# A fused graph-network, mixer and expert kernel: weight and bias loads issued earlier, and small steps of VectorE, ScalarE and GpSimd reordered

### What is the reference?

```python
w = einsum('rb,bio->rio', att, basis)        # 30 bases of 512x512 into 2 relations, for each of 2 layers
msg_r = (sigmoid(x[src] @ gate_w[r]) * x[src]) @ w[r]
gnn = segment_sum(msg of the edge's type, dst) + x @ root + bias

k, q, v = split(ln(xn) @ Wkqv + bkqv)
kp, qp = exp(k @ w.T - |k|^2/2)/16, exp(q @ w.T - |q|^2/2)/16
y = v + (qp @ (v.T @ kp).T / D) @ Wo + bo
mix = y + gelu(ln(y) @ W1 + b1) @ W2 + b2

x = x + gnn + mix
out = x + shared(ln(x)) + routed_1(ln(x)) + routed_2(ln(x))
```

### Which lines change?

- The load of the piece "k" is issued after part 7 of the bases instead of after part 11, and the six bias rows (each a vector of 512 that is written to 128 partitions, 256 KB) behind it, ahead of part 8 instead of after part 32.
- GpSimd adds the two bias rows ahead of the splits of q, v, Wo and W1 instead of behind them. The five additions of the bias to `y` no longer wait for the transposed rows `h2t` and stand ahead of the split of W2.
- VectorE makes the rest of `w` after window 3 instead of 4, and the rest of "k" after window 4 instead of 6.
- ScalarE makes the high part of `w` behind the second row squares and the counts of window 3 instead of ahead of them.

```diff
--- before.py
+++ after.py
@@ -421,7 +421,11 @@
             sp.dma_start(w_nat[:, :, :], w.rearrange("(t p) n -> p t n", p=128)).then_inc(w_in, 16)
             for i in range(4, 8):
                 load_part(i)
-            piece_after = {11: "k", 24: "q", 27: "v", 30: "Wo", 34: "W1", 40: "W2", 50: "root1", 62: "root2"}
+            load_piece("k")
+            for n, a in enumerate((bias1, bias2, bkqv[2 * D:3 * D], bo, b2, bs2)):
+                sp.dma_start(bias_row[:, n, :], a.partition_broadcast(128)).then_inc(smalls_in, 16)
+
+            piece_after = {24: "q", 27: "v", 30: "Wo", 34: "W1", 40: "W2", 50: "root1", 62: "root2"}
             chunk = 0
             for i in range(8, PARTS):
                 load_part(i)
@@ -429,9 +433,6 @@
                 while chunk < 2 * CHUNKS and i >= min(NG * chunk + (12 if NG * chunk + 12 <= WIDE else 9), PARTS - 1):
                     store_chunk(chunk)
                     chunk += 1
-                if i == 32:
-                    for n, a in enumerate((bias1, bias2, bkqv[2 * D:3 * D], bo, b2, bs2)):
-                        sp.dma_start(bias_row[:, n, :], a.partition_broadcast(128)).then_inc(smalls_in, 16)
                 if i == 39:
                     read_relations(0)
                 if i in piece_after:
@@ -562,17 +563,17 @@
             split("k")
             pool.wait_ge(count_ready, NW)
             pool.partition_all_reduce(count_max[:], count_acc[:], TP, RMAX).then_inc(count_bound, 1)
+            pool.wait_ge(smalls_in, 16 * 6)
+            own_step(pool.tensor_tensor(bias_row[:, 4, :], bias_row[:, 4, :], bias_row[:, 1, :], ALU.add))
             for name in ("q", "v", "Wo", "W1"):
                 split(name)
-            pool.wait_ge(smalls_in, 16 * 6)
-            own_step(pool.tensor_tensor(bias_row[:, 4, :], bias_row[:, 4, :], bias_row[:, 1, :], ALU.add))
 
             for t in range(NT):
                 power(t + 1, t)
-            pool.wait_ge(h2t_ready, NT)
+            for t in range(NT):
+                pool.wait_ge(yn_ready, t + 1)
+                pool.tensor_tensor(y[:, t, :], y[:, t, :], bias_row[0:TP, 4, :], ALU.add).then_inc(y_plus_b, 1)
             split("W2")
-            for t in range(NT):
-                pool.tensor_tensor(y[:, t, :], y[:, t, :], bias_row[0:TP, 4, :], ALU.add).then_inc(y_plus_b, 1)
             split("rel1_0")
             split("root1")
             split("rel1_1")
@@ -710,7 +711,7 @@
                     gate_ps = ps[:, 5, 64:64 + 2 * KT * REL].rearrange("p (a r) -> p a r", r=REL)
                     gate_w = gate_hl[:].rearrange("p l t h r -> p (l t) h r")
                     dve.tensor_tensor(gate_w[:, :, 1, :], gate_ps, gate_w[:, :, 0, :].bitcast(F32), ALU.subtract).then_inc(gate_w_ready, 1)
-                if j == 6:
+                if j == 4:
                     _, p_hi, p_lo = piece("k")
                     for t in range(KT):
                         dve.wait_ge(k_hi_done, t + 1)
@@ -718,7 +719,7 @@
                     last.then_inc(split_done, 1)
                 if j >= 6:
                     rest_of_scaled(j - 6)
-                if j == 4:
+                if j == 3:
                     for c in range(2):
                         dve.wait_ge(wt_hi_done, c + 1)
                         dve.tensor_tensor(wt_lo[:, 2 * c:2 * c + 2, :], ps[:, 5 + c, :].rearrange("p (t m) -> p t m", t=2),
@@ -1041,12 +1042,12 @@
             row_sums(1, xn)
             evac_relation(0)
             read_counts(2)
+            row_squares(1, xn)
+            read_counts(3)
             for c in range(2):
                 act.wait_ge(wt_t, c + 1)
                 act.activation(wt_hi[:, 2 * c:2 * c + 2, :], ps[:, 5 + c, :].rearrange("p (t m) -> p t m", t=2),
                                ACT.Copy).then_inc(wt_hi_done, 1)
-            row_squares(1, xn)
-            read_counts(3)
             evac_relation(1)
             row_scale(1, xn, xn2, xn2_ready)
             read_counts(4)
```

### Where does the old version spend its time?

One profiled execution on the slowest core, in us unless ns is written; L12 is line 12 of the kernel. 1 busy time (PEld: TensorE's weight loads), 2 busy tenths in 40 slices (PEclk: granted clock), 3 DMA queues, 4 the chain that ended last, 5 costly groups with the idle time before them and its releaser, 6 DMA issues.

```text
span 543.7 us, 7716 instructions
## 1 busy us (share of the span) xinstructions
PE 501.4 (92%) x2842; PEld 373.3 (69%) x2842; DVE 246.6 (45%) x521; ACT 179.9 (33%) x366; POOL 174.9 (32%) x175
## 2 busy tenths in 40 slices
PE   2798899989999998899999999999988999999994
PEld 2444457676656546665777777777777888888883
DVE  4789942213617183522200233201465557766643
ACT  2898663213200227202400433302454132232210
POOL 2103000372306223943169050410443235533310
PEclk9999999999999998999999999999998799999998
DMA  5999999969999697774062004000110852222003
GB/s 123 419 424 421 423 385 335 359 230 339 424 411 384 210 418 303 253 234 183 1 183 87 0 1 122 1 1 1 45 33 4 321 214 78 78 78 77 2 0 94
DMA packets 27650, 104.66 MB, mean 193 GB/s; under 512 B 4152, under 2 KB 4197, under 8 KB 18908
## 3 DMA queue, kind: packets, MB, share of 16 engines
q1 hardware_dynamic: 27612, 104.16, 51.7%
HBM read 98.63 MB, written 5.51 MB: 192 GB/s over the span
## 4 chain that ended last, share of the span: by engine, by line
PE 84%; DVE 5%; issue 5%; POOL 2%; ACT 1%; DVEq 1%; DMA 1%; SPq 0%; POOLq 0%
PE ps L1232 19%; PE ps L1234 18%; PE ps L1233 18%; PE ps L1256 10%; PE ps L1591 9%; PE ps L1317 5%; PE ps L1436 2%; PE ps L1240 1%; POOL piece_lo L556 1%; PE ps L1494 1%; ACT h_tmp L1020 1%; DMA out_dram<-final 1%; DVE oh_n L699 1%; DVE oh_m L700 1%; POOL piece_hi L555 1%
## 5 line engine op out<-in xcount | busy, mean ns | idle before, releaser
L601 POOL TENSOR_TENSOR ex_lo<-ex_raw,ex_hi 128x1024 fp32r<-128x1024 f32 x17 | 40.7, 2395 | 99.5 <-ACT ex_hi L1179 99.5
L1256 PE MATMUL ps<-ring,sel_att 128*32 128x512 f32 x512 | 66.9, 609 | 5.8 <-PE ps L1256 2.1
L849 DVE SCALAR_TENSOR_TENSOR u_lo<-ps,gates,u_hi 125x512 fp32r<-125x512 f32 x20 | 15.0, 751 | 94.1 <-ACT u_hi L1156 94.1
L1232 PE MATMUL ps<-piece_hi,ht_hi 128*125 128x512 f32 x140 | 56.1, 401 | 0.8 <-PE ps L1234 0.6
L1233 PE MATMUL ps<-piece_lo,ht_hi 128*125 128x512 f32 x140 | 55.1, 394 | 0.0
L1234 PE MATMUL ps<-piece_hi,ht_lo 128*125 128x512 f32 x140 | 55.1, 394 | 0.0
L910 DVE CAST hg_hi<-gated 128x314 fp32r<-128x314 f32 x32 | 37.7, 1178 | 33.3 <-PE ps L1234 32.7
L555 POOL CAST piece_hi<-piece_raw 128x512 fp32r<-128x512 f32 x28 | 19.7, 705 | 93.6 <-issue 69.3
L1232 PE MATMUL ps<-ht_hi,ex_hi 128*128 128x314 f32 x136 | 43.8, 322 | 0.0
L1234 PE MATMUL ps<-ht_hi,ex_lo 128*128 128x314 f32 x136 | 43.3, 318 | 0.0
L1233 PE MATMUL ps<-ht_lo,ex_hi 128*128 128x314 f32 x136 | 43.2, 318 | 0.0
(11 more groups left out here) (264 smaller groups left out, 1026.0 us busy)
## 6 DMA issues: line engine op xcount, KB each, us to landing
ring<-in_L_gnn_basis_dram SPq DMA_DIRECT2D x64, 1024.0 KB, 9.8
rel_dram<-stag SPq DMA_DIRECT2D x16, 256.0 KB, 8.8
w_raw<-rel_dram SPq DMA_DIRECT2D x8, 512.0 KB, 6.5
ex_raw<-in_L_ffn_W_sp_dram SPq DMA_DIRECT2D x16, 256.0 KB, 5.1
ex_raw<-in_L_ffn_W_fq_dram SPq DMA_DIRECT2D x16, 256.0 KB, 2.8
piece_raw<-in_L_mix_Wkqv_dram SPq DMA_DIRECT2D x3, 1024.0 KB, 8.7
route_all<-route_dram SPq DMA_DIRECT2D x1, 2512.0 KB, 11.7
piece_raw<-in_L_mix_W_dram SPq DMA_DIRECT2D x2, 1024.0 KB, 11.6
```

Of the source, the lines that this page charges most:

```text
L601: pool.tensor_tensor(lo, raw, hi.bitcast(F32), ALU.subtract).then_inc(ex_split, 1)
L1232: pe.matmul(target, a_hi, b_hi, start=first, stop=False, skip_group_check=skip)
L1256: last = pe.matmul(ps[32 * c:32 * c + 32, rel_bank(ch), :], sel_att[:, ch // CHUNKS, g].rearrange("p r q -> p (r q)"), ring[slot][:, c * D ...
```

### What were the times without the change?

| what | value |
|---|---|
| device time, median of 3 runs | 545.9 us |
| device time of the profiled execution | 545.9 us |
| its span in the profile | 543.7 us |
| TensorE matmul busy | 501.4 us, 92% |
| VectorE, ScalarE, GpSimd busy | 246.6, 179.9, 174.9 us |
| TensorE in the chain that ended last | 84% |
| share of the 16 DMA queues' time from 16 to 66 us | 1.01 to 1.03, at 412 to 427 GB/s |
| TensorE busy from 48 to 62 us | 11.61 of 14.00 us |
| TensorE busy from 92 to 113 us | 17.98 of 21.00 us |

### What was expected?

TensorE (92% busy) was taken to bound the kernel. From 545.9 us, +3 (counting stage), -3 (split of q) and -0.3 (additions to `y`) gave 545.6 us, range 541.8 to 549.2.

### Faster or slower?

The kernel now needs 0.87% more time.

The changed kernel takes 550.0 us (median of 20 runs, 547.38 to 550.98) against 544.87 us before (20 runs, 542.47 to 547.66); the ratio is 1.0087, with an interval of 1.0075 to 1.0099. It is slower by about 5 us, where 545.6 us and no change were forecast; the time lies above the range of 541.8 to 549.2 us. The profiled execution has a span of 547.8 us at a mean granted clock of 0.978.

The account below looks back on a forecast made before the run.

Parts of the forecast that it names:

- The loads ahead of part 8: Counting stage: 1.5 MB of bias rows ahead of part 8 in a saturated queue delay it some 3.7 us.
- VectorE's wait for ScalarE: Counting stage: VectorE waits for the high part of `w`; window 4 starts near 43.0 us, 3.8 us late, about 1 recovered.
- The two count together: Counting stage: the bias-row load delay and VectorE's delay fall into the same time, together +3 us.
- The standstill of GpSimd in the split of q: Near 110 us: the 10.66 us standstill moves to the addition of the bias rows, in idle time, giving back about 3 us.
- The earlier additions to y: At TensorE's wait for the rest of the activations, which W2 does not end: little change, -0.3 us.
- strongest way to the slower side: GpSimd's standstill stays in the split of q, or the two counting-stage delays add up instead of overlapping: 549 us.

### Why was the prediction wrong?

The main cause of the slower time is that the first stage, the counting, ends 6.5 us later (its closing reduction stands at 84.19 us instead of 77.69), because two parts of the change each hold up its window 4 by themselves, and by more than was forecast; +3 us had been put down for the stage. (The stage goes through ten windows, numbered from 0; in each VectorE makes one-hot tiles and TensorE multiplies them, and between windows TensorE takes 1 MB parts of the bases, number 8 of them right ahead of window 4.)

- **The loads ahead of part 8: mis-sized, and compared with the wrong waits; this step failed.** The prediction charged the 1.5 MB of bias rows with 3.7 us and left out that the piece `k` (1 MB) now stands ahead of part 8 as well, in a queue that was saturated from 16 us on. It also set against them 2.1 us in which TensorE already waited for parts; of these only 1.20 lay in the counting stage, at 52.41 us, the other 0.86 at 202 us, and for part 8 itself, at 40.65 us, there was no wait for a load. In the changed kernel TensorE waited 7.20 us for it. With only these loads moved in the old kernel it waited 8.25 us, and the run took 552.62 us against 543.89. With only `k` left ahead of part 8 the wait was 1.95 us, and part 8 came 5.24 us earlier than in the changed kernel.
- **VectorE's wait for ScalarE: right in its mechanism; of its cost less than half was forecast.** VectorE now makes the rest of `w` ahead of the one-hots of window 4, and for it needs the high part of `w`, which ScalarE makes later than before. VectorE was to take up the one-hots of window 4 at 43.0 us, 3.8 us late without the work that was due anyway, with about 1 us of that taken up later. The changed kernel begins them at 44.44, which is 5.25 us late: ScalarE began the high part of `w` only at 41.66, where it was to be half done at 41.7, and VectorE stood 0.86 us more behind the rest of `w`. With that reordering alone in the old kernel TensorE stood 5.18 us for one-hots and was 7.4 us late behind window 4; later waits took up 1.5 us, the counting ended 5.9 us late instead of about 2.8, and the run took 550.99 us against 543.89.
- **"The two count together": right that they overlap, but the sum of +3 us was wrong.** Behind window 4 TensorE was 7.4 us late with the reordering alone, 9.4 with the loads alone and 9.2 with both. At the end of the counting this was 5.9, 7.9 and 6.5 us. The last took up more because it also makes the rest of `k` two windows earlier, so that window 7 no longer waits for its one-hots: some 1.2 us that the prediction did not count as a gain. Because the two overlap, putting one back brought nothing: with the bias rows loaded late again the changed kernel took 550.17 us, for VectorE's wait took over with 3.78 us. With the loads, the bias addition and the moves of `w` and `k` all put back, and only the additions to `y` kept, the run took 545.52 us against 543.89.
- **The clock: not in the sum.** Behind the 7.2 us of idle time TensorE's granted clock was 0.50 for at least 4.7 us, and the counts of window 4 took 4.46 us instead of 2.87. With the reordering for `w` alone they took 5.35 us; when 30 products of zeros filled that wait, the clock stayed at 1.00, they took 3.8 us, and the counting ended 1.2 us earlier, of which about 0.9 is the clock's.
- **The standstill of GpSimd in the split of q: right in its mechanism.** It was expected to move to the addition of the bias rows and to give back about 3 us. It did move there (9.96 us ahead of that addition), and 2.05 us came back in the changed kernel between the end of the counting and the split of Wo, which starts at 137.36 us instead of 132.91. With one small addition put there in the old kernel the run took 542.54 us against 545.63.
- **The earlier additions to y: forecast as -0.3 us; the direction is wrong in the trace.** TensorE's wait for the rest of the activations did fall by 0.3 us, from 1.6 to 1.3. But the additions run beside VectorE's steps, which take 1.68 us instead of 0.68 and 1.48 instead of 0.54, and TensorE waits 2.7 us for a normalised tile, about 1 us more than it waited there before. By device time alone, with only these additions moved in the old kernel, this part is not told apart from zero (ratio 1.0014, interval 0.9982 to 1.0046).

By the two traces the account is +6.5 (counting), -2.05 (split of q), and about +1 (additions to `y`), which makes 5.5 us. The profiled executions agree with it over most of the span: the first product with `gate_row` stands at 266.2 us instead of 260.6, and the first one with `route` at 423.5 instead of 417.9, both +5.6. Over the rest the changed kernel gained 1.5 us, with a mean granted clock of 0.97 instead of 0.96, so that the spans differ by 4.1; why the clock fell for a shorter time there was not tried. The medians differ by 5.1 us. The prediction had named 549 us as its strongest way to the slower side, by two delays that add up. That the time came near it is luck: they overlapped, and each was larger.

### What carries over to other kernels?

In a saturated load queue what is put ahead of the stream delays each later part by at least about its own time (1.5 MB, 3.7 us by bytes, delayed part 8 by 5.24), so count all of it, and look for the next part that is needed and its slack, not for the place where the old kernel waited. Before moving a step of one engine ahead, look where the engine that feeds it does its half: a step that moved up behind a producer that moved down stops everything behind it. When two delays overlap, putting one back shows nothing; run each alone in the old kernel.

### What did the runs show of the hardware?

- A load that is issued early, far ahead of the transfers, can be slow to issue, and every later load of the queue then starts later. In the old kernel, by its rows on the tile of the bias rows (line, engine, operation, count, then shortest, median and longest in ns, and the first and last start), these loads are issued in 0.43 to 0.68 us each:

```profile
L434 SPq DMA_DIRECT2D bias_row<-in_L_gnn_bias_dram x2: 432/433/434, 118.9 to 119.4; - x2
L434 SPq DMA_DIRECT2D bias_row<-in_L_mix_bkqv_dram x1: 676/676/676, 119.8 to 119.8; - x1
```

  In the changed kernel, at 16 to 34 us with the DMA share at 1.01, they took 1.10 to 6.17 us each. The share alone does not decide it: in the old kernel the load of the piece `k` was issued in 0.43 us at 29.26 us with the share at 1.02, in the changed one in 2.11 us at 14.33. That the queue was full then is an inference; no row shows its length.
- TensorE's clock fell from its upper level to the lower one (granted 0.50, 1.2 GHz) in a wait of 7.2 us and in one of 5.2 us, and not where products of zeros filled the gap. It fell behind shorter waits too: in the old kernel it was 0.54 from 206 to 209 us, where TensorE's longest wait from 200 us on was 1.42 us. The Trainium skill, in "TensorE: Matmul & The Clock Gate", section "What's actually happening", says that the default state is the throttled one and that activity releases it; the traces agree: in the old kernel the products of the first window, at 16 to 21 us, last 468 ns each (median), as the slow ones of window 4 do (468 ns), and 297 ns from 24.8 us on. The granted clock of the profile reads 1.00 at 16 us, so there the length of the products is the better sign.
- GpSimd's first arithmetic of two tiles behind the reduction across partitions stood still for 10.0 to 11.5 us in every kernel here, whatever it worked on (128 by 16 elements or 128 by 512), with no row that names a cause (in the changed kernel the bracket names a load that the addition doesn't wait for). The Trainium skill, in "GPSIMD Engine Reference", section "2.1 Instruction dispatch", says that the first call to a freshly loaded kernel pays a load of code of about 6 us with no visible instruction. That nothing visible stands there agrees; the length does not, and the measured 10.7 us decides. That it is a load of code was not shown.
- VectorE's steps with GpSimd at work beside them took two to three times as long (0.68 us became 1.68, 0.54 became 1.48). The Trainium skill, in "SBUF — State Buffer", section "Who interferes with whom", says that VectorE and GpSimd share a pair of ports, and that a VectorE instruction with two inputs in SBUF contends with a GpSimd instruction that reads SBUF. The subtraction on h2 has two such inputs, and its growth by 1.0 us, beside additions of 1.5 us each, agrees. The normalised tile has one, and why it grew as much was not tried.
